# The order of GpSimd's loads, gathers and scatters in the experts, and when weights are cast

**Profiler page.** The page is one execution under the profiler, slowest core; times in us unless marked ns, Lnnn a source line. Parts: engine busy times, 40 slices in busy tenths (PEclk is TensorE's granted clock), DMA queues, the critical chain, the costliest instruction groups (busy, mean ns, idle before and its releaser), DMA issues.

```text
span 2157.0 us, 26841 instructions; the slowest of 8 cores (2115.7 to 2157.0 us)
## 1 busy us (share of the span) xinstructions
PE 1621.0 (75%) x11613; PEld 953.0 (44%) x11668; DVE 687.9 (32%) x937; ACT 567.2 (26%) x768; POOL 346.5 (16%) x464
## 2 busy tenths in 40 slices
PE   4989959999978688766999686874767377873830
PEld 1434435555534343322447363653555363753510
DVE  2545636767654252000222020220111210220148
ACT  1213358888850110000001111121112111121110
POOL 2200010000000003000001111253113620244000
PEclk9999979999999799888888898976989588975975
DMA  8799787697689645999829696827976477825754
GB/s 144 135 167 111 90 122 102 95 117 94 97 145 181 109 84 63 124 119 127 140 47 204 165 207 141 181 94 139 205 171 203 72 146 203 210 96 92 197 190 176
DMA packets 71669, 296.86 MB, mean 138 GB/s; under 512 B 36464, under 2 KB 36848, under 8 KB 47536
## 3 DMA queue, kind: packets, MB, share of 16 engines
q0 software_dynamic: 60048, 263.56, 69.7%
q1 hardware_dynamic: 11504, 31.59, 4.4%
HBM read 578.29 MB, written 96.99 MB: 313 GB/s over the span
## 4 chain that ended last, share of the span: by engine, by line
PE 43%; DMA 26%; ACT 7%; another core or an unknown queue 6%; issue 6%; POOL 6%; DVE 5%; POOLq 0%; DVEq 0%; ACTq 0%; SPq 0%
DMA Ygt<-y1d,idxall 7%; ACT F L980 6%; PE pd L921 6%; DMA wd<-wdn_b 5%; PE pG L892 5%; PE pQ L695 5%; PE pU L901 5%; PE AOps L768 4%; PE pd L863 4%; PE pc L789 3%; PE Sps L739 3%; DMA wd<-wdn,spidx 3%; DMA y1d<-ybf 3%; DMA xown<-xt 2%
## 5 line engine op out<-in xcount | busy, mean ns | idle before, releaser
L921 PE MATMUL pd<-wd,hT 128*128 128x0 bf16 x1936 | 244.8, 274 | 173.8 <-DMA wd<-wdn,spidx 85.0
L1411 DVE TENSOR_TENSOR hT<-gs,pU 128x512 bf16<-128x512 bf16 x121 | 83.2, 688 | 725.2 <-PE pU L901 615.3
L980 ACT ACTIVATE F<-Sps 128x1024 bf16<-128x1024 f32 x288 | 288.7, 1025 | 55.7 <-PE Sps L746 55.7
L1002 ACT ACTIVATE gs<-pG 128x512 bf16<-128x512 f32 x143 | 85.5, 598 | 743.0 <-PE pG L892 533.7
L921 PEld LDWEIGHTS pd<-wd,hT 128*128 128x128 bf16 x1936 | 123.2, 100 | 296.9 <-DMA wd<-wdn,spidx 85.5
L892 PE MATMUL pG<-ygT,gu 128*128 128x0 bf16 x1936 | 211.9, 261 | 46.3 <-DMA gu<-wgu 20.5
L901 PE MATMUL pU<-ygT,gu 128*128 128x0 bf16 x1936 | 198.0, 251 | 0.0
L892 PEld LDWEIGHTS pG<-ygT,gu 128*128 128x128 bf16 x1936 | 163.9, 106 | 57.8 <-DMA gu<-wgu 22.9
L768 PE MATMUL AOps<-F,VA 128*128 128x512 bf16 (+3 forms) x768 | 174.8, 330 | 18.4 <-ACT F L980 3.7
L1016 ACT ACTIVATE Dsb<-pd 128x512 bf16<-128x512 f32 x176 | 96.3, 603 | 341.3 <-PE pd L921 341.3
L739 PE MATMUL Sps<-QTA,KTA 70*128 70x512 bf16 (+3 forms) x768 | 174.5, 329 | 12.1 <-DMA QTA<-qx_b 12.1
(11 more groups left out here) (188 smaller groups left out, 1588.6 us busy)
## 6 DMA issues: line engine op xcount, KB each, us to landing
gu<-wgu POOLq DMA_DIRECT2D x85, 1024.0 KB, 18.0
wdn_b<-wdn POOLq DMA_DIRECT2D x32, 1408.0 KB, 33.5
wd<-wdn_b POOLq DMA_DIRECT2D x32, 1408.0 KB, 20.5
wgu_b<-wgu POOLq DMA_DIRECT2D x14, 1024.0 KB, 51.0
gu<-wgu_b POOLq DMA_DIRECT2D x14, 1024.0 KB, 16.1
wqT<-wqt POOLq DMA_DIRECT2D x8, 1024.0 KB, 49.9
woT<-wot POOLq DMA_DIRECT2D x16, 512.0 KB, 9.3
ACC<-xo SPq DMA_DIRECT2D x8, 1024.0 KB, 15.8
```

Source lines behind the costliest of these rows:

```text
L921: i = e.matmul(pd[m % 3][:].shape_from_register(shapes[1 + a]), hT[fc][:, 128 * a:128 * (a + 1)], wd[d % 2][:, 512 * fc:512 * (fc + 1)] .s ...
L980: e.activation(F[G % 4][:], Sps[G % 2][:], AF.Exp).then_inc(s_ae, 1)
```

**Old kernel.**

- time, median of 3 runs: 2181.52 us (2174.68 to 2184.93)
- the profiled execution: its time, and its span: 2158.82 us, 2157.0 us
- spans of the 8 cores: 2115.7 to 2157.0 us
- PE, DVE, ACT, POOL busy: 75%, 32%, 26%, 16%
- TensorE's mean granted clock, by core: 0.854 to 0.872
- software DMA queue (GpSimd's): 263.56 MB, 69.7% of 16 engines' span

**Computes.**

```
x: 8192 tokens x 2048.  D_FFN = 1408, 8 experts, top 2
x = layernorm(x + attention(x))              # 32 heads, window 1024, alibi
probs = softmax(x @ gate_w.T);  keep 2 experts per token, normalise their weights
for each expert:  h = silu(x @ w_gate[e]) * (x @ w_up[e]);  down[e] = h @ w_down[e]
shared = silu(x @ sw_gate) * (x @ sw_up) @ sw_down
x = layernorm(x + sum(gates * down) + shared)
```

**Change tried.** It does three things in GpSimd's program. The casts are cut at 8, 32 and 36 instead of 8, 28 and 34: attention issues tiles 8 to 31 (24 instead of 20), the output projection 32 to 35 (4 instead of 6), the shared expert 36 to 45 (10 instead of 12). In each position, down quarter 2 is issued behind the first `gu` tile of the next position instead of behind the fourth, quarter 3 behind the second, and tiles 2 and 3 follow quarter 3, each with a gather behind it. The four scatters of a position are issued behind the next position's fifth `gu` tile (tile 4), which waits for that position's chunk 0, instead of ahead of it.

```diff
-NPRE0, NPRE1, NPRE2 = 8, 28, 34
+NPRE0, NPRE1, NPRE2 = 8, 32, 36
...
             load_down(e, pos, 0)
             load_down(e, pos, 1)
             if pos + 1 < NP:
-                for fc in range(4):
-                    load_gu(e, pos + 1, fc)
+                load_gu(e, pos + 1, 0)
             if pos == 0:
                 gather(e, 1, 2)
             load_down(e, pos, 2)
+            if pos + 1 < NP:
+                load_gu(e, pos + 1, 1)
             if pos == 0:
                 gather(e, 1, 3)
             load_down(e, pos, 3)
-            if pos + 2 < NP:
-                gather(e, pos + 2, 0)
-                gather(e, pos + 2, 1)
-            if pos >= 1:
-                for a in range(4):
-                    scatter(e, pos, a)
-            if pos + 1 < NP:
-                for fc in range(4, NF):
-                    load_gu(e, pos + 1, fc)
-                    if fc in (7, 9) and pos + 2 < NP:
-                        gather(e, pos + 2, (fc - 3) // 2)
+            for fc in range(2, NF if pos + 1 < NP else 0):
+                load_gu(e, pos + 1, fc)
+                if fc in (2, 3, 7, 9) and pos + 2 < NP:
+                    gather(e, pos + 2, (0, 0, 0, 1, 0, 0, 0, 2, 0, 3)[fc])
+                if fc == 4 and pos >= 1:
+                    for a in range(4):
+                        scatter(e, pos, a)
+        for a in range(4):
+            scatter(e, NP - 1, a)
```

**Effect.** Faster: a run takes 3.2% less time than it did.

The changed kernel took 2109.6 us, median of 4 runs (2098.0 to 2202.9), against 2178.1 us for the kernel before, also over 4. The ratio is 0.968 with a 95% interval of 0.957 to 0.979, so it is faster by 2.1 to 4.3%. The forecast was 2122 us. Medians here are over all runs, in some of which one die ran at a lower clock and the time was longer; the ratios with intervals, and the times called "like with like", leave those out.

The account below looks back on a forecast made before the run. In the experts TensorE sets the pace except for its wait before down quarter 2. Gains of 32, 36 and 8 us make 76; less 16 for the clock leaves about 60, hence 2122 us, range 2085 to 2158.

Parts of the forecast that it names:

- The experts' waits: In experts and spills, TensorE's wait before down quarter 2 nearly goes: 32 us at four experts plus 36 us in three spills.
- the wait of 15 us ahead of quarter 2: Where an expert follows an expert, quarter 2's load queues behind four gate/up tiles; 8 us gained at each of four places.
- of 25 us in a spill: The same wait for down quarter 2 in a spill, about 25 us; 12 us gained in each of three spills.
- part of the wait would return at quarter 3: In the experts, quarter 3 follows tile 1 and tiles 2 and 3 come later, so part returns as quarter-3 or chunk waits.
- The casts: In the shared expert, TensorE waits 51.6 us for weights while casts share the DMAs; two fewer of twelve give about 8 us.
- the four casts more in attention should cost nothing: In attention, the four casts added there should cost nothing.
- The later scatters are not waited for: In the experts and spills, nothing waits for the scatters issued later; no cost was put down.
- The clock: In the experts, with waits gone TensorE may be granted a lower clock: about 2 us each, 16 us for eight.

**Why the prediction was right, and which terms were not.**

The forecast was 2122 us with a range of 2085 to 2158; measured were 2109.6 us, 68 us below the kernel before where 60 were forecast. The total is right partly by luck, because large errors cancel: the casts gave 26 us more than forecast, and the scatters cost 28 us where nothing was put down.

**The main cause.** Two things carry the gain. The first is the place of down quarters 2 and 3 in GpSimd's stream of loads. With it put back alone the changed kernel took 2162.0 us, 52 us more (46 by the ratios); and between two kernels that both have the new casts and early scatters, it was worth 62 us (2143.9 to 2081.8 us; 68 like with like). Tiles 2 and 3 and the gathers behind them moved with the quarters and were not timed apart. The second is where the casts run: with the new cuts alone the kernel took 2143.9 us, 34 us less than before (38 like with like). Against them stand the late scatters, which cost 28 us: with them early again the changed kernel took 2081.8 us (37 us by the ratios, 22 by the stages of the experts and spills). That 34 and 62 less 28 is 68 is no check, since these are the steps of one path. A check is the kernel with the new order and the late scatters but the old casts: it took 35 us less than the kernel before (44 like with like), where 62 less 28 is 34.

**The experts' waits.** The prediction said that the wait of 15 us ahead of quarter 2 and of 25 us in a spill was a load behind four tiles, and gave 68 us for its shortening. The mechanism holds, and 62 us (68 like with like) is what the clean pair of kernels shows. The split is a little off: in the four experts that an expert follows the down parts fell from 188 to 135 us while the gate and up parts grew by 8, 45 us net where 32 were forecast; the three spills gave 33 us on one die, and on the other, which holds the slowest core, 24 us against the kernel with the new casts alone and only 10 against the kernel before, where 36 were forecast. The 10 us is the better figure: in the trace of the casts alone two cores of that die lost 90 us to gaps of TensorE's own (see the last section), against 71 us on the other two. The prediction also said that part of the wait would return at quarter 3. The change moves quarter 3 ahead too, and that was the decisive point. With quarter 2 alone moved ahead, and gate and up tiles 1 to 3 of the next position between it and quarter 3, a wait of 14.8 us stood ahead of quarter 3 and the kernel took 2166.8 us, no gain at all. The gain comes from dealing the tiles out between the quarters, so that the most urgent load never has more than one tile issued between it and the quarter ahead.

The Trainium skill, on its page "DMA: Bandwidth & Descriptors", section "Anatomy of one DMA", says that a DMA engine does not wait on semaphores; the wait is the issuing sequencer's. The trace agrees: GpSimd stood 23.04 us until quarter 0 had ended and issued quarter 2 only then. The same page, section "Two DMAs through the same engine are not ordered", says that within one queue of one DMA engine the descriptors start in order. The 14.8 us of waiting behind three tiles against 2.6 us behind one fit that.

**The casts.** This term was mis-sized by a factor of four: 8 us forecast, 34 measured. The prediction looked only at the 51.6 us that TensorE waits for the shared expert's weights. There the gain was 15 us over the chunks, where 8 were forecast. It left out the output projection, where the normalised tokens have a single store buffer, so that a slow store holds up ScalarE and TensorE after it (on core 7 ScalarE waited 52.8 us for it in three waits before, 20.4 us in two with the new cuts). With two casts moved from there into attention and nothing else changed, that stage fell from 154 to 136.5 us on average, and the kernel by 12 us (23 like with like). It also left out the shared down part, which on two of eight cores ran at a clock of 0.81 before and took 96 us; with the new cuts it took 79 us on every core in three profiles. Why the clock differed wasn't tested, and that the cuts are its cause is not shown: with the old cuts and the new order two cores were at 0.81 again, but with the new cuts one profile had two cores at 0.84, and with two casts moved from the output projection and the shared expert's twelve left in place no core was below 0.97. And "the four casts more in attention should cost nothing" was wrong by some 8 us: with four casts in the projection either way, it took 145 us with four more in attention and 136.5 us with two more, and in the first case TensorE waited 9.2 us near its start for the first addition's residual tiles.

**The scatters.** "The later scatters are not waited for" was the wrong step. Nobody waits for a scatter's data, but the loads behind it wait for its issue, and a position's 2 MB move when the DMAs are busier: on core 7 a scatter landed 3.2 us after its issue before and 7.9 us after it in the changed kernel (medians). Placed behind the fifth tile, the four issues take 5.0 us of GpSimd's time in a spill, where GpSimd is the bound, and that is 14 us over three spills. The gate and up parts of the experts ahead of a spill are 9 us longer over three than with the scatters early, their down parts 3 us shorter. What part of this is issue time and what DMA load is not separated.

**The clock.** The prediction took off 16 us for a lower clock once the waits were gone. The clock didn't fall: over the eight experts, in the mean of all cores, it was 0.91 before and 0.94 in the changed kernel. TensorE's busy time in them still rose, from 576 to 582 us in the mean of the cores and from 570 to 581 us on the die with the slowest core. So 6 to 11 us of the 16 were paid, but not by the mechanism that was named; where they come from is open. The prediction had read a clock of 0.83 in a stretch 95% busy and taken it for the price of being busy. After the change the dense part of that stretch, the shared down projection, ran at 1.00 with PE 99% busy on the same core, and the second expert at 0.96 instead of 0.89; on core 0 the second expert stayed at 0.85 to 0.86.

**What to carry to other kernels.**

Where one engine issues all loads in order, a load that can only be issued late should have nothing in the queue that is needed later than it. Move a wait's whole group, since moving the first load alone moves the wait to the second. Issues that nobody waits for, such as scatters and casts, belong where the issuing engine and the DMAs are idle: look for what they stand ahead of, not for who waits for them. A change of several parts should be timed in its parts even when the sum is as forecast; here one part cost some 28 us, and the kernel without it is the faster one.

**What the runs showed of the hardware.**

**One die's spills are slower.** The spill positions are the same code with next to no tokens, yet their gate and up parts take 85 us for three on one die and 133 on the other. There PE stands in short gaps inside groups of matmuls, put down to "issue". Four lines of PE's timeline of the changed kernel, in a spill on core 0:

```profile
1401.54 0.16 PE L900 MATMUL pU<-ygT,gu 128*128 128x0 bf16 x1 [1.13 <-issue]
...
1405.12 0.16 PE L891 MATMUL pG<-ygT,gu 128*128 128x0 bf16 x1 [0.49 <-issue]
1405.83 0.27 PE L891 MATMUL pG<-ygT,gu 128*128 128x0 bf16 x4 [0.54 <-issue]
1407.27 0.23 PE L891 MATMUL pG<-ygT,gu 128*128 128x0 bf16 x3 [1.17 <-issue]
```

Summed over the gate and up matmuls and the transposes of the experts and spills, these gaps are 73 to 81 us on the cores of one die in the changed kernel and 15 to 18 us on the other's (65 to 71 and 20 to 22 us in the kernel before). In the profiles of before and after it was cores 0 to 3, in all six experiments cores 4 to 7. What starves PE there was not tested. It matters for the metric, which goes by the slowest core: on that die the down parts of the three spills held only 73 us before, against 109 on the other, so there was less wait to remove.

**The clock under a dense load isn't one value.** The shared expert's down part is dense on all cores at about the same time. On core 7 it ran at a clock of 0.81 and took 96 us before; after, it ran at 1.00 and took 79 us. The page "TensorE: Matmul & The Clock Gate" of the Trainium skill, section "Seeing it yourself", says that a whole die goes to 13/16 of the clock once three of its cores run dense matmuls, and stays there while the load lasts. The level of 0.81 agrees with that. The 1.00 on all eight cores after the change doesn't; nor do cores 4 and 5, of core 7's die, which had 0.98 and 1.00 in the same stage before.
